# Sixteen-bit copies of fifteen weight matrices kept in DRAM after the first of eight passes

## The edit

A DRAM tensor `wscr` holds 15 blocks of 128 x 8192 bf16. In the first tile each matrix is loaded as before, and GpSimd's queue then waits until it has landed and stores the SBUF buffer to its block; that queue goes on to the next load only after this. In the seven other tiles each load reads the block, bf16 to bf16, 16 KB of one partition in one piece, in place of eight rows of 1024 float32 per partition.

```diff
+    wscr = nc.dram_tensor("wscr", [NW * 128, 8192], BF16, kind="Internal").ap()
...
+                if gi < NW:
+                    def f(gp, gi=gi, prev=prev, wi=wi):
+                        sem = wdma_sem(gi)
+                        if prev >= 0:
+                            gp.wait_ge(s_pe.h, tok[("wfree", prev)])
+                            gp.wait_ge(sem.h, sem.n)
+                            gp.wait_ge(s_wsc.h, 16 * prev)
+                        gp.dma_start(
+                            out=(w1 if gi % 2 == 0 else w2)[:, :]
+                            .rearrange("p (c m) -> p c m", m=1024),
+                            in_=wdram[wnames[wi]].rearrange(
+                                "(c p) m -> p c m", p=128),
+                        ).then_inc(sem.h, 16)
+                        sem.n += 16
+                        gp.wait_ge(sem.h, sem.n)
+                        gp.wait_ge(s_wsc.h, 16 * gi)
+                        gp.dma_start(
+                            out=wscr[wi * 128:(wi + 1) * 128, :],
+                            in_=(w1 if gi % 2 == 0 else w2)[:, :],
+                        ).then_inc(s_wsc.h, 16)
+                        s_wsc.n += 16
+                    block.gpsimd(f)
+                else:
+                    def f(gp, gi=gi, prev=prev, wi=wi):
+                        sem = wdma_sem(gi)
                         gp.wait_ge(s_pe.h, tok[("wfree", prev)])
                         gp.wait_ge(sem.h, sem.n)
-                    gp.dma_start(
-                        out=(w1 if gi % 2 == 0 else w2)[:, :]
-                        .rearrange("p (c m) -> p c m", m=1024),
-                        in_=wdram[wnames[gi % NW]].rearrange(
-                            "(c p) m -> p c m", p=128),
-                    ).then_inc(sem.h, 16)
-                    sem.n += 16
-                block.gpsimd(f)
+                        if gi < 2 * NW:
+                            need = wi + 1
+                            if prev < NW:
+                                need = max(need, prev + 1)
+                            gp.wait_ge(s_wsc.h, 16 * need)
+                        gp.dma_start(
+                            out=(w1 if gi % 2 == 0 else w2)[:, :],
+                            in_=wscr[wi * 128:(wi + 1) * 128, :],
+                        ).then_inc(sem.h, 16)
+                        sem.n += 16
+                    block.gpsimd(f)
```

More of the change, by code:

```diff
@@ L309, in build_program @@
         wdma_state = {"next": 0}
+        s_wsc = Sem(ctx.enter_context(nc.semaphore("s_wsc")))
         def pump_wdma():
@@ L316, in pump_wdma @@
                     break
-                def f(gp, gi=gi, prev=prev):
-                    sem = wdma_sem(gi)
-                    if prev >= 0:
+                wi = gi % NW
+                if gi < NW:
[23 more added lines that the diff above has]
+                        sem = wdma_sem(gi)
```

## What the kernel has to compute

```python
# x: (8, 4096, 1024) float32; every weight of the first part is 1024x1024
n = layernorm(x)
xp = silu(n @ W_in.T)
alpha, beta = sigmoid(xp @ W_alpha.T), sigmoid(xp @ W_beta.T)
v = tanh(xp @ W_v.T)
h[t] = alpha[t] * h[t-1] + beta[t] * v[t]          # scan over time
x = x + (h * silu(h)) @ W_out.T
y = layernorm(x); g = rmsnorm(y)
q = g @ Wq; k, v = split((g @ Wdown) @ Wup)        # Wdown 1024x64, Wup 64x2048
u = y + attention_over_16_heads(q, k, v) @ Wo
h2 = rmsnorm(u); gate = softmax(h2 @ Wg)           # 8 experts
out = x + u + sum_e gate[e] * (h2 @ We[e])         # We: 8 x 1024x1024
```

## The kernel as it stood

| | before |
|---|---|
| median of 3 runs | 4147.49 us (4133.1 to 4317.07) |
| the profiled execution, its time | 4133.49 us |
| span of its slowest core, which the profile shows | 4131.8 us |
| spans of all cores | 4090.8 to 4131.8 us |
| PE (TensorE matmul) busy | 2538.6 us, 61% of the span |
| DVE, ACT busy | 1295.3 us (31%), 1095.6 us (27%) |
| GpSimd's DMA queue | 252.08 MB, 36.1% of 16 engines' span |
| read from HBM, written | 521.27 MB, 16.78 MB |

### One profiled run, no edit

The page is one execution under the profiler, slowest core; times in us unless marked ns, Lnnn a source line. Parts: engine busy times, 40 slices in busy tenths (PEclk is TensorE's granted clock), DMA queues, the critical chain, the costliest instruction groups (busy, mean ns, idle before and its releaser), DMA issues.

```text
span 4131.8 us, 38484 instructions; the slowest of 8 cores (4090.8 to 4131.8 us)
## 1 busy us (share of the span) xinstructions
PE 2538.6 (61%) x12352; PEld 1183.4 (29%) x12352; DVE 1295.3 (31%) x1817; ACT 1095.6 (27%) x2410; POOL 107.6 (3%) x128
## 2 busy tenths in 40 slices
PE   4545955469553695546955468554686537865478
PEld 1222422224222242222422233222342223422233
DVE  1433223332233322333223332333323243232432
ACT  2351023410234102341024410244102431024310
POOL 0000000000000000000000000000000000000000
PEclk9756977569785697756978579775797757987579
DMA  6411744118441184401845018350283502824025
GB/s 109 82 21 21 131 93 82 21 21 139 86 83 20 21 143 82 85 18 21 143 82 93 9 27 141 77 97 6 35 141 70 102 1 41 143 61 82 1 51 112
DMA packets 136399, 288.45 MB, mean 70 GB/s; under 512 B 4808, under 2 KB 5064, under 8 KB 136208
## 3 DMA queue, kind: packets, MB, share of 16 engines
q0 software_dynamic: 126960, 252.08, 36.1%
q1 hardware_dynamic: 9248, 33.91, 2.3%
HBM read 521.27 MB, written 16.78 MB: 130 GB/s over the span
## 4 chain that ended last, share of the span: by engine, by line
PE 45%; DMA 17%; DVE 14%; ACT 9%; issue 8%; ACTq 4%; DVEq 4%; SPq 0%; POOLq 0%
PE bank L1389 14%; DMA w<-we 9%; DMA w<-w_outT 4%; PE bank L1096 3%; PE bank L577 3%; PE bank L803 3%; PE bank L403 3%; DMA w<-w_vT 3%; PE bank L1330 3%; PE bank L450 3%; ACTq L900 2%; ACT kpot L895 2%; DVE xph L1004 2%; PE bank L1026 2%; PE bank L930 2%
## 5 line engine op out<-in xcount | busy, mean ns | idle before, releaser
L1389 PE MATMUL bank<-qpg,w 128*128 128x512 bf16 x4096 | 908.0, 384 | 90.4 <-DMA w<-we 46.3
L1389 PEld LDWEIGHTS bank<-qpg,w 128*128 128x128 bf16 x4096 | 401.3, 99 | 605.7 <-issue 143.6
L1362 DVE TENSOR_TENSOR qpg<-xph,ybuf 128x4096 bf16<-128x4096 bf16 x64 | 283.2, 4425 | 508.0 <-PE bank L1389 506.5
L1406 ACT ACTIVATE acomb<-bank 128x512 f32<-128x512 f32 x64 | 38.2, 597 | 1140.5 <-PE bank L1389 1136.4
L982 ACT ACTIVATE hfm<-bank,sstat 128x128 bf16<-128x128 f32 x512 | 180.9, 376 | 423.3 <-DVE sstat L956 414.3
L1026 PE MATMUL bank<-cpb_s,xph 128*128 128x128 bf16 x512 | 74.8, 300 | 297.3 <-DVE xph L1004 273.7
L956 DVE TENSOR_REDUCE sstat<-bank 128x4 f32<-128x512 f32 x128 | 88.5, 691 | 469.3 <-PE bank L933 400.8
L486 PE MATMUL bank<-xph,w 128*128 128x512 bf16 x512 | 133.0, 407 | 163.4 <-DMA w<-w_vT 125.8
L577 PE MATMUL bank<-ln1g,w 128*128 128x512 bf16 x512 | 128.3, 417 | 164.0 <-DMA w<-w_outT 164.0
L879 PE MATMUL bank<-zb,wupb 64*128 64x512 bf16 x128 | 73.2, 584 | 153.1 <-ACT vpu L895 109.1
L516 DVE TENSOR_TENSOR bvxu<-ybuf,bvxu 128x512 f32<-128x512 f32 x64 | 44.3, 692 | 299.0 <-ACT ybuf L507 293.8
(11 more groups left out here) (137 smaller groups left out, 3151.0 us busy)
## 6 DMA issues: line engine op xcount, KB each, us to landing
w<-we POOLq DMA_DIRECT2D x64, 2048.0 KB, 14.5
w<-w_inT POOLq DMA_DIRECT2D x8, 2048.0 KB, 14.7
w<-w_aT POOLq DMA_DIRECT2D x8, 2048.0 KB, 15.2
w<-w_bT POOLq DMA_DIRECT2D x8, 2048.0 KB, 14.6
w<-w_vT POOLq DMA_DIRECT2D x8, 2048.0 KB, 14.2
w<-w_outT POOLq DMA_DIRECT2D x8, 2048.0 KB, 19.7
w<-wq POOLq DMA_DIRECT2D x8, 2048.0 KB, 34.3
w<-wo POOLq DMA_DIRECT2D x8, 2048.0 KB, 13.9
```

Of the source, the lines that this page charges most:

```text
L1362: r = v.tensor_tensor(qpg[:, (e % 2) * 4096:(e % 2) * 4096 + 4096] .rearrange("p (c q) -> p c q", q=512), h2v[:, :, :], ybuf[:, e * 512:(e ...
L1389: last_pe = pe.matmul(bk[:, :], wslice(wbuf, kc, mc), qpg[:, (e % 2) * 4096 + kc * 512: (e % 2) * 4096 + (kc + 1) * 512], start=(e == 0 an ...
```

## A guess before measuring

TensorE was taken to wait for weights, 336 us in all. From 4147 us, 145 us saved and 36 us lost in the first tile gave 4038, and less contention 4035 us; range 3985 to 4095.

## Timing with the edit

The kernel now needs 2.9% less time.

The changed kernel takes 4020.12 us (median of 9 runs, 4010.09 to 4137.24), against 4145.62 us for the kernel before (10 runs, 4127.04 to 4346.44). The ratio is 0.9713, with a 95% interval of 0.9687 to 0.9739: about 119 us, or 2.9%, faster. The profiled execution took 4010.78 us, its slowest core 4008.8 us; that core and the one shown before are both core 5.

A forecast was written before the change was run, and what follows sets the result against it.

The forecast's parts named there:

- 8.4 us for a load: Weight loads of the later tiles: 2 MB of bf16 in 16 KB pieces lands in about 8.4 us, instead of 14.5.
- w_vT: 38 us forecast: Seven later tiles: w_vT's exposed load falls from 13.9 to 8.4 us, saving 5.5 us each, 38 us.
- The experts: 40 us forecast: Expert loads of 8.4 us fit under 14.2 us of matmul of the expert before; 7/8 of their wait goes, 40 us.
- w_outT: 67 us forecast: Seven later tiles: w_outT, sharing engines with wq, takes half its time, 9.7 us; saves 9.6 us each, 67 us.
- forecast 5 us gain of w_outT in the first tile: First tile: w_outT, now alone ahead of wq, gains some 5 us.
- The first tile: 36 us forecast: First tile: fifteen stores of 2 MB run beside loads, most hidden under the attention stage; about 36 us lost.
- 6 forecast: First tile: w_vT's load grows by 6 us.
- six that grow by 6 us each: First tile: the six exposed expert loads grow by perhaps 6 us each.
- a little less contention forecast: Output stores: a little less contention with them takes the time from 4038 to 4035 us.
- the 4147 us that the sum started from: Whole kernel before the change: 4147 us, from which the savings were taken and the first tile's loss added.

## Looking back

### Why the prediction was right

The forecast was 4035 us, with 3985 to 4095 as its range, and faster by over 2% at 70 in 100. Measured were 4020.12 us and a ratio of 0.9713 (0.9687 to 0.9739).

**The main cause.** TensorE waits less for weights, because a load that reads 2 MB of bf16 lands in 8.1 us where one that reads 4 MB of float32 landed in 14.5. On the slowest core TensorE's waits for w_vT, w_outT and the experts in the last seven tiles fell from 289.5 to 137.8 us; as median of the cores those tiles became 3556.6 - 3406.7 = 149.9 us shorter, and the first tile 593.8 - 555.6 = 38.2 us longer.

**Bytes or pieces.** The change did two things to a load: it reads a 16-bit copy, half the bytes, and it reads it in long pieces. Kernels with one of the two each show what they are worth, in the time of the last seven tiles (median of the cores; the one with float32 in one piece reads the weights' rows in another order, so it computes other products):

| | rows of 1024 elements | one piece per partition |
|---|---|---|
| float32, 4 MB read | 3556.6 us | 3514.8 us |
| bf16, 2 MB read | 3431.4 us | 3406.7 us |

Half the bytes save 125.2 us with rows and 108.1 us with long pieces; long pieces save 41.8 and 24.7 us. The bytes are the main cause, the pieces a second one.

The copy also takes the cast out of the load, and no run took out one without the other (a copy kept in float32 would). What GpSimd's queue took of the 16 engines in the later tiles (packets, MB written, share), in order for float32 in rows (600 to 4131 us), float32 in one piece (570 to 4092 us), bf16 in rows (620 to 4047 us) and bf16 in one piece (600 to 4008 us):

```profile
q0 software_dynamic: 105797, 213.34, 35.5%
q0 software_dynamic: 14832, 216.01, 32.3%
q0 software_dynamic: 54384, 216.01, 19.2%
q0 software_dynamic: 14832, 216.01, 17.1%
```

Share times stretch, over the loads of 2.097 MB in it, is 12.3, 11.0, 6.4 and 5.7 us of every engine for one load. Per byte read that is nearly the same with the cast as without, which fits a load priced by the bytes that it reads, but does not prove that the cast is free.

The prediction took its 8.4 us for a load from an output store of 1 MB "in large pieces" that landed in 4.2 us. That store's pieces are rows of 1024 float32, 4 KB, as in the weight loads before the change. So the row priced the bytes and told nothing of 16 KB pieces; that twice 4.2 us came so near to 8.1 is in part luck.

The Trainium skill, in "DMA: Bandwidth & Descriptors", section "Anatomy of one DMA", gives 2.0 us plus the bytes at 436 GB/s, which makes an estimate of 6.8 us for 2 MB. The shortest load from the copy took 7.9 us, the median one 8.1, so each came out over the estimate. The same page's section "Specifications" has transfers at full rate from 512 bytes on; here rows of 2 KB took 9.7 us where pieces of 16 KB took 8.1, and the measurement decides.

**w_vT: 38 us forecast, 43.0 found.** The load is exposed in whole, and it took 8.00 us in one later tile instead of the 8.4 estimated. The forecast also put its saving at that of one tile, 13.91 us before; the mean wait of the seven was 15.3 us (107.3 / 7) and became 9.2.

**The experts: 40 us forecast, 40.4 found.** The load now fits under the matmuls of the expert before it, and the wait is gone in the last seven tiles.

**w_outT: 67 us forecast, 68.3 found, by a reason that was partly wrong.** The step was that w_outT shares the engines with wq and takes half its time. But in the changed kernel's first tile wq's load was issued only after w_outT had landed, and w_outT still took 20.87 us (21.23 before). x's load for the next tile was issued 9.1 us after it and shared the engines. In a later tile of the changed kernel w_outT landed at 1176.19 us, and x's load went out at 1175.92 us: they hardly meet. So the forecast 5 us gain of w_outT in the first tile did not come (its wait went from 22.2 to 21.9 us). How the old 19.29 us divides between wq and x was not isolated; in the first tile of a kernel whose stores SyncE's queue issued, where x's load left only after w_outT had landed and wq's was in flight, it took 17.9 us, so both seem to count.

**The first tile: 36 us forecast, 37.6 found on the slowest core, made up otherwise.** The experts' stage of the first tile, before and then after, in each line the stretch, then: us, busy us of PE, PEld, DVE, ACT and POOL (count), granted clock, DMA share, GB/s.

```profile
402.80:522.30 119.50, 113.36 (x512) 49.96 (x512) 35.40 (x8) 0.00 (x0) 6.13 (x7) 0.98 0.73 123
```

```profile
411.90:563.80 151.90, 124.71 (x512) 52.79 (x512) 35.40 (x8) 0.00 (x0) 9.22 (x13) 0.88 0.76 180
```

PE's groups of that tile, the experts' and those that wait for w_vT, before and then after:

```profile
L1389 PE MATMUL bank<-qpg,w 128*128 128x512 bf16 x512 | 113.4, 383 | 11.4 <-DMA w<-we 5.9 <-DVE qpg L1362 5.5
L486 PE MATMUL bank<-xph,w 128*128 128x512 bf16 x64 | 16.8, 409 | 23.1 <-DMA w<-w_vT 18.5 <-DVE bvxu L516 4.6
```

```profile
L1417 PE MATMUL bank<-qpg,w 128*128 128x512 bf16 x512 | 124.7, 410 | 32.6 <-DMA w<-we 22.4 <-DVE qpg L1390 10.3
L514 PE MATMUL bank<-xph,w 128*128 128x512 bf16 x64 | 16.6, 406 | 31.2 <-DMA w<-w_vT 26.6 <-DVE bvxu L544 4.6
```

The stage began 9.1 us later, for the most part by w_vT's wait, which grew by 8.1 us (6 forecast), and took 32.4 us longer; behind it some 4 us came back, because the output store held VectorE for less. The chain of waits after the change (start us, us, what) is one load behind the other:

```profile
428.30 14.86 DMA w<-we
444.40 19.92 DMA w<-we
465.56 19.29 DMA w<-we
486.27 19.99 DMA w<-we
...
508.16 18.53 DMA w<-we
527.94 19.54 DMA w<-we
```

The first of them, beside which no store runs, takes 14.86 us; the five others run beside the store of the load before and take 18.5 to 20.0. The forecast had six that grow by 6 us each, 36 us; it was five, by about 4 to 5. TensorE's waits for loads in the stage grew from 5.9 to 22.4 us, 16.5 us, and not by 36. But its own matmuls of the stage grew too, from 113.4 to 124.7 us, its waits for VectorE from 5.5 to 10.3, and w_outT's 5 us gain did not come. These, which the forecast didn't have, made up for loads that grew less. So that 36 us met 37.6 is luck in part. With the stores put on SyncE's queue, so that GpSimd's queue no longer waits for each load to land, the first tile still ended 32.9 us later than before, in one execution: most of the price fits shared engines, not the order. The stores alone, with float32 loads throughout, made the kernel 1.49% slower (1.20 to 1.78%).

**The output stores: a little less contention forecast, more found.** VectorE's wait for them fell from 55.7 to 36.5 us over the whole span. That is larger than the 3 us allowed for it, though not all of it lies on the path to the end; with 5 us more for w_vT it is the likeliest reason that the change gained 119 us where the sum had 112 (4147 to 4035). That was read from the traces, not tried. The rest of the distance from 4035 to 4020 lies for the most part in the 4147 us that the sum started from (the 119 us are 4137 to 4018).

### What to carry to other kernels

Where weights are read many times and cast on each way in, and the engine stands still for whole loads, price a 16-bit copy by its bytes: the first pass pays for the stores (38 us here for 15 matrices), each later pass earns the shorter exposed loads (21 us here). Count only the loads that end last in their wait: 56 expert loads in seven tiles, more than half of all, gave 40 us, while 14 loads of w_vT and w_outT gave 111. And separate bytes from layout before crediting either: one contiguous piece per partition alone, with no copy and no store, was worth 1% (in a kernel that read the weights' rows in another order).

### What the runs showed of the hardware that was not expected

- **Long pieces on one queue slowed a load on the other.** When the float32 weight loads had long pieces instead of rows, x's load on the other queue went from 17.6 to 24.5 us to landing, and w_outT, beside it, from 19.7 to 16.0. The Trainium skill, in "DMA: Bandwidth & Descriptors", section "Queues, rings and completion order", says that a DMA engine takes turns between queues packet by packet. The trace fits that: the same 252.08 MB went through GpSimd's queue in 19440 packets instead of 126960, and the queue with the longer packets got its loads through sooner; no run varied this alone.
- **Where TensorE waited a few us ahead of each expert, its clock fell too.** In the first tile's experts' stage of the changed kernel the granted clock of the stretch was 0.88 against 0.98 (1 is the level of 2.4 GHz, the other level is 1.2), and the mean matmul took 410 ns instead of 383. The same stage showed 0.87 with the stores on SyncE's queue and 0.92 with the stores but float32 loads throughout. That the gaps are the reason was not tried by itself.
- **Short rows hurt a store most beside a load.** In rows of 2 KB instead of one piece per partition, a load of the copy took 9.7 us instead of 8.1. A store with no load beside it took 8.4 to 9.0 us instead of 6.6 to 7.7 (three and four stores), much the same loss; the five stores of the experts' stage that ran beside a float32 load took 11.1 to 12.0 us instead of 7.6 to 7.8.
